# One distance product and one one-hot instruction for each group of four edge chunks

### Which function is being tuned?

```python
q = linear(x, wq, bq); k = linear(x, wk, bk); v = linear(x, wv, bv)
scores = jnp.sum(q[dst] * k[src], axis=-1) * scale
scores = scores + (edge_weight[:, None] @ we + be)[:, 0]
seg_max = jax.ops.segment_max(scores, dst, num_segments=n)
exp_s = jnp.exp(scores - seg_max[dst])
denom = jax.ops.segment_sum(exp_s, dst, num_segments=n)
attn = exp_s / jnp.maximum(denom[dst], 1e-12)
out = jax.ops.segment_sum(v[src] * attn[:, None], dst, num_segments=n)
...
```

### Which lines change?

The distance table of a group is made by one product over 20 rows instead of four over 5 rows: the four chunks' row terms stand under one another in `dist_rows`, and `dist_rhs` is block-diagonal, so that the four chunks come out side by side in the same 512 columns of a bank. The loads of the row terms are cut into pieces of one chunk's length for that. The four one-hots of a group are written by one VectorE instruction of 128x500 after the first of the two sums; before, an instruction of 128x250 stood after each sum.

```diff
--- before.py
+++ after.py
@@ -118,7 +118,7 @@
         win_col = sb("win_col", [P, NW // TILE])
         pmod = sb("pmod", [P, 1])
         dist_line = sb("dist_line", [1, DIST, LO], BF16)
-        dist_rhs = sb("dist_rhs", [DIST, LO], BF16)
+        dist_rhs = sb("dist_rhs", [GC * DIST, GC * LO], BF16)
         before = sb("before", [P, P])
         node_id = sb("node_id", [P, NT])
         wq_sb = sb("wq_sb", [P, KH, D])
@@ -203,8 +203,7 @@
         stage = view(STAGES * GROUP * LO).rearrange("p (s k l) -> p s k l", s=STAGES, k=GROUP)
         assert at[0] <= SBLK * SUB * TABW
         at[0] = SBLK * SUB * TABW
-        LOADW = LOADG * GC * CHUNK
-        dist_rows = view(LOADW)[0:DIST, :].bitcast(BF16).rearrange("p (s c) -> p s c", s=2)
+        dist_rows = view(LOADG * CHUNK)[0:GC * DIST, :].bitcast(BF16).rearrange("p (s c) -> p s c", s=2)
         assert at[0] <= edges_end
         step_end = at[0]
 
@@ -335,7 +334,7 @@
         xs_in, w_in, out_done = ([sem(f"{n}{q}") for q in range(ES)] for n in ("xs_in", "w_in", "out_done"))
 
         NWB = NW // TILE
-        NCONST = 9
+        NCONST = 10
         x_t = x.rearrange("(t p) d -> p t d", p=TILE)
         rows_t = rows_dram.ap().rearrange("(t p) c -> p t c", p=TILE)
         w1_v = W1.rearrange("e (p k) h -> p e (k h)", k=KH)
@@ -480,7 +479,9 @@
             sp.dma_start(dist_dram.ap().rearrange("c l -> (c l)").unsqueeze(0),
                          dist_line[:, :, :].rearrange("o c l -> o (c l)")).then_inc(dist_in, 16)
             sp.wait_ge(dist_in, 16)
-            sp.dma_start(dist_rhs[:, :], dist_dram.ap()).then_inc(dist_in, 16)
+            sp.wait_ge(consts_set, NCONST)
+            for k in range(GC):
+                sp.dma_start(dist_rhs[k:GC * DIST:GC, k * LO:(k + 1) * LO], dist_dram.ap()).then_inc(dist_in, 16)
 
             for dst_ap, src_ap in params:
                 sp.dma_start(dst_ap, src_ap, allow_slow_non_contiguous=True).then_inc(params_in, 16)
@@ -500,8 +501,11 @@
 
 
             def load_rows(n, s):
-                sp.dma_start(dist_rows[2:DIST, s, :], term_rows.ap().rearrange("c i e -> c (i e)")[
-                    :, bass.ds(n * LOADW, LOADW)]).then_inc(rows_in[s], 16)
+                for c in range(3):
+                    r = (2 + c) * GC
+                    sp.dma_start(dist_rows[r:r + GC, s, :].rearrange("k (g e) -> k g e", g=LOADG),
+                                 term_rows.ap()[c, :, :].rearrange("(g k) e -> k g e", k=GC)[:, bass.ds(n * LOADG, LOADG), :]
+                                 ).then_inc(rows_in[s], 16)
 
             sp.wait_ge(terms_stored, 16 * SUB * SBLK)
             load_rows(0, 0)
@@ -591,6 +595,7 @@
                            allow_small_or_imprecise_dtypes=True).then_inc(consts_set, 1)
             nc.gpsimd.memset(kT[:, :, :, TILE:LO], 0.0).then_inc(consts_set, 1)
             nc.gpsimd.memset(minus_half[:, :], -0.5).then_inc(consts_set, 1)
+            nc.gpsimd.memset(dist_rhs[:, :], 0.0).then_inc(consts_set, 1)
 
             pool.wait_ge(kv_params_in, 16 * len(first_params))
             pool.wait_ge(consts_set, NCONST)
@@ -609,7 +614,7 @@
                         gath[:, b, u, :], None, edge_tab.ap()[:, :],
                         bass.IndirectOffsetOnAxis(ap=cidx[:, u, b:b + 1], axis=0)).then_inc(gath_in[b], 16)
 
-            nc.gpsimd.memset(dist_rows[0:2, :, :], 1.0).then_inc(ones_set, 1)
+            nc.gpsimd.memset(dist_rows[0:2 * GC, :, :], 1.0).then_inc(ones_set, 1)
 
 
             pool.wait_ge(arow_set, 1)
@@ -1067,17 +1072,13 @@
                 V_.tensor_tensor(q_lo[:, s, :, :], qT[:, s, :, :], q_hi[:, s, :, :].bitcast(F32), ALU.subtract).then_inc(q_split, 1)
 
 
-            def one_hot(g, s, k):
-                cols = slice(k * SUB, (k + 1) * SUB)
-                ins = V_.tensor_tensor(Xs[:, s, cols, :], iota_row[:, 0:TILE].unsqueeze(1).to_broadcast([P, SUB, TILE]),
-                                       code_tab[:, bass.ds(g * GC + k * SUB, SUB)].unsqueeze(2).to_broadcast([P, SUB, TILE]),
-                                       ALU.is_equal)
-                if k == GROUP - 1:
-                    ins.then_inc(x_ready, 1)
+            def one_hots(g, s):
+                V_.tensor_tensor(Xs[:, s, :, :], iota_row[:, 0:TILE].unsqueeze(1).to_broadcast([P, GC, TILE]),
+                                 code_tab[:, bass.ds(g * GC, GC)].unsqueeze(2).to_broadcast([P, GC, TILE]),
+                                 ALU.is_equal).then_inc(x_ready, 1)
 
             for g in range(STAGES - 1):
-                for k in range(GROUP):
-                    one_hot(g, g, k)
+                one_hots(g, g)
 
             def sums(g, j, i):
                 q = j % STAGES
@@ -1098,8 +1099,8 @@
                         ins = V_.scalar_tensor_tensor(stage[0:TILE, q, k, :], prev,
                                                       keep_tab[0:TILE, bass.ds(g * GROUP + k, 1)], ps, ALU.mult, ALU.add)
                     ins.then_inc(sum_ord if k < GROUP - 1 else sums_ready, 1)
-                    if not (isinstance(i, int) and i == TURNS - 1 and j > BODY - STAGES):
-                        one_hot(g + STAGES - 1, (q - 1) % STAGES, k)
+                    if k == 0 and not (isinstance(i, int) and i == TURNS - 1 and j > BODY - STAGES):
+                        one_hots(g + STAGES - 1, (q - 1) % STAGES)
 
             turns(dve, sums)
 
@@ -1405,7 +1406,7 @@
             pe.wait_ge(hT_ready, NT)
             pe.wait_ge(q_ready, NT + 1)
             pe.wait_ge(vs_ready, NT)
-            pe.wait_ge(dist_in, 32)
+            pe.wait_ge(dist_in, 16 * (1 + GC))
             pe.wait_ge(ones_set, 1)
             pe.wait_ge(keep_set, 1)
             pe.wait_ge(tab_set, SBLK)
@@ -1414,12 +1415,10 @@
 
 
                 if j % LOADG == 0:
-                    pe.wait_ge(rows_in[j // LOADG], 16 * loads)
-                for k in range(GC):
-                    c = ((j % LOADG) * GC + k) * CHUNK
-                    ins = mm(bank[2 + s][:, k * LO:(k + 1) * LO], dist_rows[:, j // LOADG, c:c + CHUNK], dist_rhs[:, :],
-                             start=True, stop=True)
-                ins.then_inc(dist_done, 1)
+                    pe.wait_ge(rows_in[j // LOADG], 16 * 3 * loads)
+                c = j % LOADG * CHUNK
+                mm(bank[2 + s][:, 0:GC * LO], dist_rows[:, j // LOADG, c:c + CHUNK], dist_rhs[:, :], start=True,
+                   stop=True).then_inc(dist_done, 1)
 
             distances(0, 0, 0, 1)
             distances(1, 1, 1, 1)
```

### What did one profiled run look like?

One profiled execution on the slowest core, in us unless ns is written; L12 is line 12 of the kernel. 1 busy time (PEld: TensorE's weight loads), 2 busy tenths in 40 slices (PEclk: granted clock), 3 DMA queues, 4 the chain that ended last, 5 costly groups with the idle time before them and its releaser, 6 DMA issues.

```text
span 1740.0 us, 41859 instructions
## 1 busy us (share of the span) xinstructions
PE 1626.7 (93%) x11398; PEld 1364.2 (78%) x11398; DVE 1205.4 (69%) x3379; ACT 942.5 (54%) x2928; POOL 251.1 (14%) x315
## 2 busy tenths in 40 slices
PE   6989999999799999999989999999999997994786
PEld 5978888888688888888768888888888886992454
DVE  6848888898589889898855555555555545888232
ACT  4767888888578888888723333333333332551111
POOL 0050000000000000000010011111110001772575
PEclk9999999999799999999999999999999998996799
DMA  9153333333433333333432222111112230111774
GB/s 190 64 154 90 94 93 95 95 94 94 135 88 94 95 94 94 94 95 93 108 70 79 80 80 79 72 70 71 71 74 80 77 102 10 48 60 40 218 228 116
DMA packets 209260, 164.27 MB, mean 94 GB/s; under 512 B 34273, under 2 KB 201134, under 8 KB 205797
## 3 DMA queue, kind: packets, MB, share of 16 engines
q1 hardware_dynamic: 178268, 96.76, 20.9%
q0 software_dynamic: 16544, 57.40, 9.4%
q10 hardware_dynamic: 14400, 9.55, 2.0%
HBM read 82.33 MB, written 85.50 MB: 96 GB/s over the span
## 4 chain that ended last, share of the span: by engine, by line
PE 85%; DMA 4%; DVE 4%; issue 3%; POOL 2%; ACT 2%; ACTq 0%; POOLq 0%; DVEq 0%; SPq 0%
PE bank L1435 31%; PE bank L1468 16%; PE bank L1456 12%; PE bank L1420 9%; PE bank L1475 3%; PE bank L1500 3%; PE bank L1356 2%; DMA arena<-rows_dram,arena 2%; PE bank L1508 2%; PE bank L1361 1%; PE bank L1363 1%; DMA adj<-arena 1%; POOL out L687 1%; PE bank L1339 1%; ACT arena L804 1%
## 5 line engine op out<-in xcount | busy, mean ns | idle before, releaser
L778 ACT ACTIVATE arena<-bank,tables 128x128 f32<-128x128 f32 x2048 | 583.5, 368 | 150.0 <-PE bank L1420 149.8
L1435 PE MATMUL bank<-arena 128*125 128x128 f32 x4096 | 589.7, 288 | 12.2 <-DVE arena L1072 12.2
L1435 PEld LDWEIGHTS bank<-arena 128*125 128x125 f32 x4096 | 491.6, 189 | 66.0 <-DVE arena L1072 12.6
L1072 DVE TENSOR_TENSOR arena<-iota_row,tables 128x250 f32<-128x250 f32 x1024 | 421.4, 412 | 3.4 <-issue 3.4
L1098 DVE SCALAR_TENSOR_TENSOR arena<-arena,tables,bank 125x128 f32<-125x128 f32 x1023 | 352.1, 344 | 91.5 <-PE bank L1435 43.1
L1468 PE MATMUL bank<-V,arena 125*125 125x256 f32 x1250 | 297.1, 383 | 5.6 <-ACT arena L804 5.6
L804 ACT COPY arena<-bank 125x500 f32<-125x500 f32 (+1 forms) x175 | 90.7, 532 | 379.3 <-PE bank L1475 379.3
L1468 PEld LDWEIGHTS bank<-V,arena 125*125 125x125 f32 x1250 | 224.0, 189 | 38.0 <-ACT arena L804 10.3
L1139 DVE CUSTOM_DVE_ANT_0 arena<-arena 125x3200 f32<-125x3200 f32 x25 | 87.3, 3494 | 222.6 <-ACT arena L787 222.6
L632 POOL COPY gidx<-arow 125x1 uint32 (+1 forms) x25 | 36.3, 1450 | 1191.0 <-DVE wk_sb L1139 860.6
L1420 PE MATMUL bank<-dist_rhs,arena 5*128 5x128 bf16 x2048 | 202.4, 218 | 2.0 <-ACT arena L778 1.1
(11 more groups left out here) (236 smaller groups left out, 1519.0 us busy)
## 6 DMA issues: line engine op xcount, KB each, us to landing
adj<-arena SPq DMA_DIRECT2D x512, 125.0 KB
q_dram<-arena ACTq DMA_DIRECT2D x25, 125.0 KB, 2.3
wq_sb<-q_dram SPq DMA_DIRECT2D x25, 125.0 KB, 7.9
rows_dram<-tables SPq DMA_DIRECT2D x25, 125.0 KB
rows_dram<-x SPq DMA_DIRECT2D x25, 125.0 KB
V<-in_x SPq DMA_DIRECT2D x5, 560.0 KB
tables<-in_x SPq DMA_DIRECT2D x5, 560.0 KB
V<-w_dram SPq DMA_DIRECT2D x40, 65.3 KB
```

The lines of the kernel that those rows point to most:

```text
L778: ins = nc.scalar.activation(Ys[:, q, k, :], bank[2 + s][:, k * LO:(k + 1) * LO], ACT.Relu, scale=nval_tab[:, bass.ds(i, 1)])
L1072: ins = V_.tensor_tensor(Xs[:, s, cols, :], iota_row[:, 0:TILE].unsqueeze(1).to_broadcast([P, SUB, TILE]), code_tab[:, bass.ds(g * GC + k ...
L1435: ins = mm(o, Xs[:, j % STAGES, k, :], Ys[:, j % STAGES, k, :], start=(k % SUB == 0), stop=(k % SUB == SUB - 1))
```

### How long did it take before?

| what | value |
|---|---|
| median of 3 runs (lowest to highest) | 1741.11 us (1739.36 to 1749.37) |
| the profiled execution: its own time | 1741.84 us |
| its span in the trace, mean granted clock | 1740.0 us, 0.967 |
| TensorE busy from 560 to 830 us (270 us) | 270.00 us |
| VectorE busy in the same stretch | 242.76 us |
| ScalarE busy in the same stretch | 220.87 us |
| TensorE busy, granted clock from 450 to 478 us | 15.78 us, 0.68 |
| DMA engines' share from 560 to 830 us | 0.33, 94 GB/s |

### What was predicted before the run?

TensorE was taken to bound the 512 groups, before and after, its group falling from 1.39 us to 1.07 + 0.23 = 1.30 us. Saving 0.085 x 512 = 44 us, with nothing for the loads, the forecast was 1699 us, between 1689 and 1719.

### What happened to the run time?

New time over old: 1.0124, so slower.

The change makes the kernel slower: 1761.05 us (median of 4 runs, 1759.6 to 1761.37) against 1740.23 us before (1736.48 to 1749.37), a ratio of 1.0124 with a 95% interval of 1.0102 to 1.0147. The span of the profiled execution is 1759.6 us at a mean granted clock of 0.968 (before 1740.0 us, 0.967).

A forecast was written before the change was run, and what follows sets the result against it.

The forecast's parts named there:

- TensorE's group falls to 1.30 us: In the 512 groups, four f32 products (1.07 us) plus one distance product (0.23 us) make 1.30 us, 0.09 us less.
- the forecast 44 us: Saving over the whole stage from TensorE's shorter group: 0.085 us times 512 groups.
- 0.23 us for a product of 512 columns: Cost of the merged distance product, read from the attention stage, where one-pass products of 512 columns start 0.23 us apart.
- 0.26 + 0.60 + 0.41 = 1.27 us for VectorE: VectorE's group: sum 0.26, wide one-hot 0.60, back-to-back sum 0.35 plus semaphore 0.06 us; just below TensorE's 1.30 us.
- Row loads in pieces, shortened memset, DMA: Loads arrive eight groups ahead, DMA engines are a third busy, the memset is off the stage's path: given no effect.
- The strongest slower case, 1.45 us a group and 1772 us: VectorE's sum, wide one-hot and sum stop overlapping: 0.34 + 0.67 + 0.34 us plus 0.10 us of semaphores, 0.06 above 1.39.
- The chance of 0.02 for slower: Probability given to the kernel being slower by over 1%; faster by over 1% had 0.93, within 1% 0.05.

### Why was the prediction wrong?

The forecast was 1699 us, in a range of 1689 to 1719; the measured time is 1761.05 us against 1740.23 us. The main cause of the measured outcome is on VectorE: the single 128x500 one-hot leaves the second sum of a group and the first sum of the next back to back, and as the later one needs the result of the earlier, they start 0.57 to 0.60 us apart. From sum to one-hot, one-hot to sum and sum to sum VectorE then needs 0.26 + 0.59 + 0.60 = 1.45 us a group (measured over 187 groups: 1.44) and sets the pace, where TensorE had set 1.39 us. With the one-hots changed alone the kernel took 1760.39 us, ratio 1.0148 (1.0094 to 1.0201); with the distance product changed alone 1734.21 us, ratio 0.9979 (0.9948 to 1.0011).

**"TensorE's group falls to 1.30 us": failed.** The prediction divided the 0.32 us of the four distance products by four and set these 0.08 us each against one product of 0.23 us. But the 0.32 us ran from the first distance product to the f32 product behind them, and isn't four equal parts. Narrow stretches of the trace of the kernel before, TensorE alone (start us, length us, and how many instructions the row joins), show the single starts:

```profile
561.76 0.33 PE L1420 MATMUL bank<-dist_rhs,arena 5*128 5x128 bf16 x3
...
561.81 0.27 PE L1420 MATMUL bank<-dist_rhs,arena 5*128 5x128 bf16 x2
562.01 0.38 PE L1435 MATMUL bank<-arena 128*125 128x128 f32 x1
```

The first starts at 561.69, the second at 561.76, the third at 561.81. The last two together end at 562.08, and one takes about 0.213 us, so the fourth starts near 561.87: the starts lie 0.05 to 0.07 us apart. Then 0.14 us pass to the f32 product at 562.01. So the four cost about 4 x 0.055 = 0.22 us and 0.10 us once. The one product of 512 columns took 0.31 to 0.32 us in all, from its start to the f32 product. With the four issued twice, four more cost 0.43 us at half clock, and half of that is 0.054 us each. The merge alone brought a group from 1.392 to 1.385 us, 0.007 us less where the prediction had 0.09; the forecast 44 us were never there. (44 us off the 1741 us of before is also 1697 us, and the forecast said 1699 us without a reason for the 2 us.) The Trainium skill, "TensorE: Matmul & The Clock Gate", section "Back-to-back issue gap", has N/2.4 + 2.5 ns for N columns as the isolated gap between matmuls at full clock, 56 ns for 128 columns and 216 ns for 512, and for a sustained stream of weight loads and products about 81 ns and 131 ns. The starts of this trace, 0.05 to 0.07 us apart with a weight load for each product, agree with the 56 ns and not with the 81 ns; here the measurement decides. An estimate from that page's formula has one product of 512 columns save 8 ns over four of 128, and the trace agrees: 0.007 us a group.

**"0.23 us for a product of 512 columns": right for the rows it was read from, wrong for this place.** In the attention stage each such product is followed by one like it. Here a 128-column f32 product follows, and its first weight load starts 0.31 to 0.32 us after the distance product in every kernel where nothing else holds it. With TensorE's wait for the one-hots moved from between the two to ahead of both, it stayed at 0.31 us; the time was 1736.77 us, 0.9979 of the kernel before, the same ratio as without the move. What the 0.10 us are stays open.

**"0.26 + 0.60 + 0.41 = 1.27 us for VectorE": two terms right, one mis-sized.** The 0.26 us from a sum to the one-hot behind it held, and the wide one-hot's estimated 0.60 us was 0.59. The two sums back to back were put at a sum's length and 0.06 us for a semaphore, a figure that no row of the kernel before shows; they measured 0.57 to 0.60 us. The pause between them is 0.25 us, not 0.06, and with the address of the keep factor fixed, so that the sequencer has no register work for it, the pause fell to 0.13 us and the time to 1731.92 us. So it has two halves: completion, wait and start, and the sequencer's register work for the next instruction, which stands behind the wait in program order. Before, a one-hot between any two sums hid both. With the dependence itself left out (the first sum of a group reads a constant and doesn't wait), in one run, the pause was gone, TensorE set 1.38 us a group, and the time was 1739.79 us. The Trainium skill, "VectorE: DVE Perf Modes", section "The DRAIN you can't avoid", reports that a semaphore after each of eight copies costs nothing extra. Here an instruction that waits for nothing starts 0.26 us after a sum, and a sum that waits for it 0.47 us after it, 0.60 us with its register work; for this dependent pair the measurement decides.

**Row loads in pieces, shortened memset, DMA: right to give them nothing.** With those in place and the one-hots as before, the time was 1734.21 us against 1737.89 us.

**The strongest slower case, 1.45 us a group and 1772 us:** its size a group was right by luck, as its mechanism wasn't what happened. It had every VectorE instruction of a group stop overlapping the next; only one pair in three does, with a much longer pause. And the 1772 us took 0.06 us from all 512 groups, where 1.44 us was measured in most of them and 1.385 us in the others. With TensorE's real 1.39 us as the bound, VectorE's forecast 1.27 us left 0.12 us of room, and the mis-sized pause alone (0.19 us too short) used it up. The chance of 0.02 for slower came from two sizes that were each taken from a neighbouring row without asking what follows the instruction in its new place.

### What carries over to other kernels?

Before merging small matmuls, find the starts of the single ones: here they lay 0.05 to 0.07 us apart for 128 columns, and merging four into one of 512 columns saved only 0.007 us a group. Where an engine starts its instructions in program order, as VectorE does in these traces, work that stands between two dependent instructions is worth more than its own time, as it hides completion, wait and register work; fewer and wider instructions can uncover these. To price a dependent pair, read start to start of such a pair in the trace, or assume the whole pause until one is seen, and name for each new neighbour what it waits for.

### What did the runs show of the hardware?

- The 20-row weight load took 0.091 us and the 5-row one 0.093 us (means of 512 and 2048), so the number of rows made no difference here.
- With four more small bf16 products a group TensorE stayed at a granted clock of 0.50 (the 1.2 GHz level) through the stage, to about 1640 us, and the kernel took 2521.91 us where 1851 us was expected; this is one run, and why the clock stayed there is not shown. TensorE was busy for 100 of 100 us there, but the kernel before was busy all the time too, at a granted clock of 1.00.
- Before and after, the stage has one long hold, at about 455 to 480 us, where VectorE waits for a store of `adj` (14.0 us before, 17.0 us after), with four or five groups at half clock behind it. Its longest wait was 13.7 to 17.6 us in four of the other kernels too, and 8.8 us and then 4.3 us in the one with the distance product alone. What sets its length stays open.
